# Experts: two experts' slot digits ahead of the rest, and a list and a gather for each of the two

### Which function is being tuned?

```python
logits = xn @ router_weight.T + router_bias
probs = softmax(logits, axis=-1)
_, idx = top_k(logits.T, capacity)            # 512 tokens for each of 16 experts
xe = xn[idx]
h = gelu(einsum('ecd,efd->ecf', xe, fc1_weight) + fc1_bias[:, None, :])
y = einsum('ecf,edf->ecd', h, fc2_weight) + fc2_bias[:, None, :]
gates = take_along_axis(probs.T, idx, axis=1)
output = zeros.at[idx].add(y * gates)         # then divided by the sum of a token's gates
```

### Which lines change?

The first two groups now hold one expert each (`GROUPS`, `AHEAD`). The digits of experts 0 and 1 are taken out first; those of the other 14 are made later, partly in `shares_stage` (the slot numbers) and otherwise at k = 0 (`other_digits`), ahead of the masks of experts 2 and 3. Masks, list product and list of expert 0 come first; those of expert 1 follow behind expert 0's list. The two use different places in the mask buffers (`place`) and different PSUM banks. GpSimd waits for expert 0's list alone before its first gather. The 40 dummy products that followed the first list product become 8 between the two list products and 24 after the second, now written into `ps_y`; the 16 before the first list product stay. The diff, without the lines that only rename an index in `hot_stage`, `row_values` and `listed`:

```diff
-    GROUPS = ((0, 2), (2, 4), (4, 8), (8, 12), (12, 16))
+    GROUPS = ((0, 1), (1, 2), (2, 4), (4, 8), (8, 12), (12, 16))
+    AHEAD = 2
...
         def group_of(k):
-            return k + 1 if k is not None and 0 <= k and k + 1 < NG else None
+            return k + AHEAD if k is not None and 0 <= k and k + AHEAD < NG else None
+
+        def place(g):
+            return g if g < AHEAD else 0
...
-            for e in range(members(0)):
-                row_values(0, e)
+            for g in range(AHEAD):
+                for e in range(members(g)):
+                    row_values(g, e)
...
             eng.wait_ge(hot_hi_ready, 1)
             keep_warm(16)
             listed(0, RING - 1)
-            eng.wait_ge(list_read, 1)
-            keep_warm(40)
+            keep_warm(8)
+            listed(1, RING - 2)
+            keep_warm(24)
+            eng.wait_ge(list_read, AHEAD)
...
             eng.wait_ge(tokens_done, 1)
-            link(eng.tensor_scalar(slot_i[:, :, :].rearrange("p t e -> p (t e)"),
-                                   ring[:, 0:2].rearrange("p a b -> p (a b)"), -1.0, None, ALU.add))
-            eng.tensor_scalar(digit_i[:, 1], slot_i[:, :, :], 5, None, ALU.arith_shift_right)
-            link(eng.tensor_scalar(digit_i[:, 0], slot_i[:, :, :], LO - 1, None, ALU.bitwise_and))
-            eng.tensor_copy(hi_b[:, :, :], digit_i[:, 1])
-            link(eng.tensor_copy(lo_b[:, :, :], digit_i[:, 0]))
+            turned = ring[:, 0:2].rearrange("p a (q j e) -> p (a q j) e", j=NJ, e=E)
+
+            def digits(experts):
+                link(eng.tensor_scalar(slot_i[:, :, experts], turned[:, :, experts], -1.0, None, ALU.add))
+                eng.tensor_scalar(digit_i[:, 1, :, experts], slot_i[:, :, experts], 5, None, ALU.arith_shift_right)
+                link(eng.tensor_scalar(digit_i[:, 0, :, experts], slot_i[:, :, experts], LO - 1, None, ALU.bitwise_and))
+                eng.tensor_copy(hi_b[:, :, experts], digit_i[:, 1, :, experts])
+                link(eng.tensor_copy(lo_b[:, :, experts], digit_i[:, 0, :, experts]))
+
+            def other_digits():
+                experts = slice(AHEAD, E)
...
+            digits(slice(0, AHEAD))
...
             def shares_stage():
                 eng.wait_ge(soft, 4)
-                link(eng.tensor_scalar(taken[:, :, :, :].rearrange("p q j e -> p (q j e)"),
-                                       ring[:, 0:2].rearrange("p a b -> p (a b)"), 0.0, None, ALU.is_gt))
+                link(eng.tensor_scalar(slot_i[:, :, AHEAD:], turned[:, :, AHEAD:], -1.0, None, ALU.add))
+                link(eng.tensor_scalar(taken[:, :, :, :].rearrange("p q j e -> p (q j) e"), slot_i[:, :, :], 0, None, ALU.is_ge))
+                list_stage(0, RING - 1)
+                hot_stage(1)
                 link(eng.tensor_tensor(part[:, :, :], probs[:, :, :], taken[:, :, :, :].rearrange("p q j e -> p (q j) e"), ALU.mult))
-                list_stage(0, RING - 1)
+                list_stage(1, RING - 2)
                 link(eng.tensor_reduce(tile_sum[:, :], part[:, :, :], AX_X, ALU.add))
...
             def stages(at, k):
+                if k == 0:
+                    other_digits()
                 if group_of(k) is not None:
                     hot_stage(group_of(k))
```

More of the change, by code:

```diff
@@ L835, in row_values @@
                 eng.wait_ge(hot_hi_ready, g + 1)
+                e += place(g)
                 eng.activation(values[:, :, e, 0], hot_hi[:, :, e], ACT.Copy, scale=row_n[:, 0:1]).then_inc(row_values_ready, 1)
-            for e in range(members(0)):
-                row_values(0, e)
+            for g in range(AHEAD):
+                for e in range(members(g)):
+                    row_values(g, e)
             def stages(at, k):
@@ L880, in keep_warm @@
                 for _ in range(n):
-                    eng.matmul(ring[:, RING - 1, :], warm[:, 0:P], warm[:, :], start=True, stop=True)
+                    eng.matmul(ps_y[:, 1], warm[:, 0:P], warm[:, :], start=True, stop=True)
             def router(at, k):
@@ L912, in listed @@
             def listed(g, bank):
-                n = members(g)
+                n, first = members(g), place(g)
                 eng.wait_ge(hot_lo_ready, g + 1)
@@ L917, in listed @@
                 for t in range(NT):
-                    mm = eng.matmul(ring[0:LO * n, bank, 0:DIG * n], hot_lo[:, t, 0:n].rearrange("p e l -> p (e l)"),
-                                    values[:, t, 0:n].rearrange("p e v h -> p (e v h)"),
+                    mm = eng.matmul(ring[0:LO * n, bank, 0:DIG * n], hot_lo[:, t, first:first + n].rearrange("p e l -> p (e l)"),
+                                    values[:, t, first:first + n].rearrange("p e v h -> p (e v h)"),
                                     start=t == 0, stop=t == NT - 1)
@@ L1126, in hot_stage @@
                 n = b - a
-                if g:
+                if g >= AHEAD:
                     eng.wait_ge(list_done, g)
-                for e in range(n):
+                first = place(g)
+                for e in range(first, first + n):
                     ins = eng.tensor_tensor(hot_hi[:, :, e], iota_lo[:, 0:HI].unsqueeze(1).broadcast_to([P, NT, HI]),
-                                            hi_b[:, :, a + e].unsqueeze(2).broadcast_to([P, NT, HI]), ALU.is_equal)
+                                            hi_b[:, :, a + e - first].unsqueeze(2).broadcast_to([P, NT, HI]), ALU.is_equal)
                 ins.then_inc(hot_hi_ready, 1)
-                for e in range(n):
+                for e in range(first, first + n):
                     ins = eng.tensor_tensor(hot_lo[:, :, e], iota_lo[:, :].unsqueeze(1).broadcast_to([P, NT, LO]),
-                                            lo_b[:, :, a + e].unsqueeze(2).broadcast_to([P, NT, LO]), ALU.is_equal)
+                                            lo_b[:, :, a + e - first].unsqueeze(2).broadcast_to([P, NT, LO]), ALU.is_equal)
                 ins.then_inc(hot_lo_ready, 1)
                 eng.wait_ge(hot_hi_ready, g + 1)
-                for e in range(n):
+                for e in range(first, first + n):
                     ins = eng.tensor_tensor(values[:, :, e, 1], hot_hi[:, :, e],
```

### What did one profiled run look like?

One profiled execution on the slowest core, in us unless ns is written; L12 is line 12 of the kernel. 1 busy time (PEld: TensorE's weight loads), 2 busy tenths in 40 slices (PEclk: granted clock), 3 DMA queues, 4 the chain that ended last, 5 costly groups with the idle time before them and its releaser, 6 DMA issues. The chain is left out here.

```text
span 4078.6 us, 43502 instructions
## 1 busy us (share of the span) xinstructions
PE 3514.3 (86%) x14538; PEld 2196.0 (54%) x14538; DVE 2697.6 (66%) x4084; ACT 1957.6 (48%) x3030; POOL 2288.8 (56%) x1269
## 2 busy tenths in 40 slices
PE   6999999962999987888888888888888867289998
PEld 3555555531666653555555555555555555156665
DVE  5555555368631128888889999988999996764111
ACT  3333333250221125777777777777777765122111
POOL 1111111100655516899999999999999991055553
PEclk8999999985999998789989999988999978699999
DMA  1000010061344440000000000000000005134443
GB/s 66 31 31 31 31 33 30 25 214 16 88 115 118 111 114 23 16 16 16 16 1 16 16 16 16 16 16 16 16 11 6 11 11 166 59 78 108 117 112 69
DMA packets 194127, 206.04 MB, mean 51 GB/s; under 512 B 34832, under 2 KB 180624, under 8 KB 193952
## 3 DMA queue, kind: packets, MB, share of 16 engines
q1 hardware_dynamic: 165280, 169.20, 13.1%
q0 software_dynamic: 28672, 34.63, 4.8%
HBM read 152.40 MB, written 51.38 MB: 50 GB/s over the span
## 5 line engine op out<-in xcount | busy, mean ns | idle before, releaser
L1471 POOL TENSOR_TENSOR b_hc<-b_du,b_b_all 128x1024 f32<-128x1024 f32 x512 | 1198.0, 2370 | 93.1 <-PE b_ps_y L1835 52.9
L1635 ACT ACTIVATE b_ps_a<-b_delta,b_a_log 128x512 f32<-128x512 f32 x1024 | 686.7, 689 | 273.1 <-DVE b_hc L2018 270.3
L2018 DVE TENSOR_TENSOR_SCAN b_hc<-b_ps_a,b_carry,b_hc 128x512 f32<-128x512 f32 x512 | 622.8, 1264 | 55.3 <-ACT b_ps_a L1635 50.7
L2018 DVE TENSOR_TENSOR_SCAN b_hc<-b_ps_a,b_hc 128x512 f32<-128x512 f32 x512 | 607.0, 1212 | 69.4 <-ACT b_ps_a L1635 63.7
L1835 PEld LDWEIGHTS b_ps_y<-b_ident,b_hc 128*128 128x128 f32 x4096 | 524.7, 151 | 166.9 <-issue 84.1
L1835 PE MATMUL b_ps_y<-b_ident,b_hc 128*128 128x128 f32 x4096 | 582.9, 289 | 17.7 <-POOL b_hc L1481 17.7
L2033 DVE TENSOR_TENSOR b_hc<-b_hc,b_ps_c 128x1024 f32<-128x1024 f32 x352 | 422.3, 1200 | 54.5 <-PE b_ps_c L1842 53.3
L1481 POOL TENSOR_TENSOR b_hc<-b_hc,b_c_some 128x1024 f32<-128x1024 f32 x160 | 379.1, 2369 | 70.1 <-DVE b_carry L2024 65.2
L231 POOL TENSOR_TENSOR a_sq<-a_hs 128x1024 f32<-128x1024 f32 x16 | 30.9, 1933 | 674.4 <-DVE a_hs L506 674.4
L370 PE MATMUL a_ring<-a_h,a_w_mlp 128*128 128x512 f32 x768 | 344.5, 597 | 5.7 <-DVE a_h L477 5.7
L846 ACT ACTIVATE f_hid<-f_ring,f_b 128x512 f32<-128x512 f32 x128 | 87.9, 687 | 349.5 <-PE f_ring L937 349.5
(11 more groups left out here) (443 smaller groups left out, 5829.4 us busy)
## 6 DMA issues: line engine op xcount, KB each, us to landing
f_w<-in_f_w SPq DMA_DIRECT2D x32, 1024.0 KB, 7.5
g_w<-in_f_w SPq DMA_DIRECT2D x32, 1024.0 KB, 7.5
b_xr<-x SPq DMA_DIRECT2D x17, 512.0 KB, 4.4
a_xt<-in_x SPq DMA_DIRECT2D x16, 512.0 KB, 3.3
a_xr<-in_x SPq DMA_DIRECT2D x16, 512.0 KB, 4.4
x<-a_yt SPq DMA_DIRECT2D x16, 512.0 KB, 3.2
f_xt<-x SPq DMA_DIRECT2D x16, 512.0 KB, 4.7
rows_tab<-f_xn SPq DMA_DIRECT2D x16, 512.0 KB, 3.2
```

The lines of the kernel that those rows point to most:

```text
L1471: eng.tensor_tensor(hc[:, u % RING], du[:, Hu % 2, 2 * i:2 * i + 2], b_all[:, n].unsqueeze(1).broadcast_to([P, 2, CH]), ALU.mult).then_inc ...
L1635: eng.activation(ps_a[:, q % BANKS], delta[:, H % 2, 2 * i + j], ACT.Exp, scale=a_log[:, 2 * i + j, n:n + 1]).then_inc(a_ready, 1)
L2018: eng.tensor_tensor_scan(h, ps_a[:, (2 * m + j) % BANKS], h, first, ALU.mult, ALU.add).then_inc(scanned, 1)
```

### How fast was the old version?

| | before |
|---|---|
| time, median of 3 runs (lowest to highest) | 4067.97 us (4066.92 to 4076.14) |
| the profiled execution: its time, its span | 4080.38 us, 4078.6 us |
| PE busy | 3514.3 us (86%) |
| DVE busy | 2697.6 us (66%) |
| POOL busy | 2288.8 us (56%) |
| ACT busy | 1957.6 us (48%) |
| mean granted TensorE clock | 0.918 |

### What did the forecast say?

A chain of VectorE's digits and masks, TensorE's list product and GpSimd's gather bounds the layer's start; of 5 to 6 us won, 3.7 stay, less 0.5: some 3.2 us, twice, about 6.5, giving 4061.5 us (4055 to 4069).

### What happened to the run time?

Change in run time: +0.14%.

The kernel with the change takes 4076.6 us (median of 22 runs, 4073.86 to 4082.45) against 4071.01 us before (22 runs, 4066.92 to 4078.52): ratio 1.0014, 95% interval 1.0008 to 1.002. It is slower by about 5.6 us where 6.5 us less than the first 4067.97 us were expected.

A forecast was written before the change was run, and what follows sets the result against it.

The forecast's parts named there:

- The first list and gather come earlier: Start of each expert layer: fewer digits and masks first, so the first transposes start about 5 to 6 us earlier.
- The shares come about as late as they did, and the masks of experts 2 and 3 with them: First expert, VectorE: shares ready about 2 us later, their copy at about 3604.8, masks done at about 3616.6.
- TensorE then waits some 2 us for these masks: After the first half of the first expert's second product, about 3614.5: TensorE waits some 2 us for masks.
- A lower clock behind the wait costs 0.5 us: TensorE products behind that mask wait: a lower clock takes perhaps 0.5 us off each layer's gain.
- The rival with a loss: Gathers slow beside VectorE's masks, share gathers land 6 us later; each layer loses 2 us: 4072 us; no separate chance.

### Why was the prediction wrong?

The forecast was 4061.5 us (4055 to 4069), 6.5 us under the 4067.97 us known then; measured were 4076.6 us against 4071.01 before.

- *The first list and gather come earlier: right, a little too high.* Expected were 5 to 6 us at the first transposes of gathered rows on TensorE; they came 4.1 us earlier in the fourth layer and 5.3 in the second, counted like all such times here from VectorE's first instruction on the slot numbers. The digits were put at 1.1 us and took 1.13. Not counted: the transposes also stand behind expert 1's list product and 24 dummy products in TensorE's program, and started where the dummies ended, with no idle time.
- *The shares come about as late as they did, and the masks of experts 2 and 3 with them: right.* The copy of the shares was put 38.3 us behind the slot numbers and came at 37.6, the masks' end at 50.1 and came at 49.2.
- *TensorE then waits some 2 us for these masks, at the list product of experts 2 and 3: this is the step that failed.* It took the masks to have one reader, the list product. They have another: ScalarE copies them, and in its program the copy stands between the third and the fourth activation of the first expert. In the kernel before ScalarE waited 0.78 us there in the fourth layer, which cost nothing (with the copies moved behind the activations the kernel before took 4069.23 us against 4069.47). With the change the products moved up by 4 to 5 us and the mask didn't; ScalarE stood 10.19 us, four activations that were ready stayed behind the copy, four PSUM banks stayed full, and TensorE stood 5.82 us in the fourth layer and 6.00 us in the second, inside the first expert's first matrix product. All that follows in TensorE's program moved back with it: the list product came 55.7 us behind the slot numbers, not 50.
- *A lower clock behind the wait costs 0.5 us: too small.* The granted clock fell to 0.70 in the 5.7 us of the wait and was 0.60 in the 4.3 us behind it (a mix of the two levels, 1.2 and 2.4 GHz). The last four products took 3.68 us, at the full clock's pace (28 in 12.26 us) 1.75: some 1.9 us in place of 0.5.
- *The rival with a loss, 4072 us through slower gathers and late masks,* had the right engine waiting for the right mask, but not by gathers: with them as slow as they were and only ScalarE's copies moved, the kernel took 4063.7 us.

The main cause, then: a wait of ScalarE in program order, not the work that was moved. With the mask copies behind the activations and nothing else changed, the kernel with the change went from 4077.0 us (timed again beside them) to 4063.7 us; with the masks made ahead of the wait for the shares, to 4060.3 us. Against the kernel before on the same chip (4069.7 us) the first of these wins 6.0 us, close to the 6.5 us of the forecast. That closeness is partly luck: in its trace the two stretches from the slot numbers to the list product of experts 2 and 3 are together 9.7 us shorter than before, and 4.4 us of that is the first matrix product, which ran in 13.97 us in both layers and had taken 16.70 and 15.67; the forecast had not counted it. The Trainium skill, "PSUM — Partial Sum Buffer", section "Engine vs sequencer instructions", says that the queues of ScalarE, VectorE and GpSimd are strictly first in, first out; the trace agrees, with 10.19 us in which no activation passed the copy.

How far the loss reaches: the traces show 3.1 to 5.2 us in these stretches, the times 5.6 and 7.3 us. What is beyond that is seen in no other part of the traces than the scans of the state-space layer, which the change doesn't touch: without them the traced executions took 2243.9 and 2245.2 us with the change and 2241.7 to 2242.3 us before, 1.6 to 3.5 us apart, while the scans took 1824.2 to 1838.1 us in one and the same kernel. A longer program isn't seen to cost anything (with as many instructions added to the kernel before it took 4065.4 us, 4.5 us less). The kernel before timed against itself came out 5.2 us apart, so a difference of this size alone would not have shown that the change is slower; that the expected gain of 6.5 us was missed, and where, is shown by the traces.

### What carries over to other kernels?

Before moving a stage up, list every reader of what it still waits for, and look where in each reader's program the wait stands: a wait of 0.78 us on ScalarE that cost nothing ahead of the change became 10.19 us there, and 5.82 us on TensorE, when the work around it moved and its source didn't. Work that only keeps an engine busy has a place in that order too: here dummy products, and not the gather, were what the first transposes stood behind. Work that an engine has to do some time in a stretch belongs behind what others need of it at once, or its input has to be made in the idle time of its source; here VectorE idled 11.5 us right ahead of the late masks. And time a kernel against itself before reading a difference of one part in a thousand, and take out of the traces what the change doesn't touch: without the scans three executions of the kernel before lay within 0.6 us, with them within 14.1.

### What did the runs show of the hardware?

The granted clock around the wait, fourth layer of the change (stretch, length, busy us of PE, PEld, DVE, ACT, POOL, then the clock):

```profile
...
3582.00:3597.00 15.00, 13.71 (x39) 6.26 (x37) 2.41 (x5) 3.23 (x4) 5.96 (x7) 1.00 0.61 52
3597.00:3602.70 5.70, 0.01 (x1) 0.01 (x1) 5.63 (x6) 1.78 (x3) 2.96 (x3) 0.70 0.06 4
3602.70:3607.00 4.30, 4.30 (x12) 2.19 (x13) 4.30 (x4) 3.30 (x5) 0.00 (x0) 0.60 0.02 4
3607.00:3614.00 7.00, 7.00 (x35) 5.97 (x33) 2.66 (x5) 0.09 (x1) 0.00 (x0) 1.00 0.00 0
...
```

TensorE ran at full clock ahead of the wait, did nothing for 5.7 us, and was at 0.60 for the next 4.3 us; the second product (7.07 us) is at full clock again. Shorter gaps were not alike: with some 2 us of idle time ahead of the first transposes and 1.2 us behind them, the first product of the kernel before took 16.70, 15.67 or 13.97 us in different executions and layers, and 15.67 us behind 0.61 us in one execution with ScalarE's copies moved. What decided between them isn't shown.

An indirect DMA took GpSimd 0.95 us to issue with VectorE idle, and 1.82 and 1.95 us beside VectorE's masks and the product that follows them, which read two operands from SBUF. The Trainium skill, "SBUF — State Buffer", section "SBUF: two separate sides", says that such a VectorE instruction and a GpSimd instruction that reads SBUF exclude one another. The lengths agree with it only in part: in the kernel before, an issue at 3603.02 us lay wholly beside a mask and took 0.95 us. No run here takes one of the two away.

The scans of the state-space layer, which no run touches, took 1824.2 to 1838.1 us, both ends in the same kernel: the largest scatter of the whole execution (everything else took 2241.7 to 2242.3 us in three traces of it).
